# Softmax layers of a decoder: norm, projection and heads in one block, the first stacks built by the engines

## What was changed

In the three softmax layers the projection moves into the block of the heads. The sixfold stacks of groups 0 and 1 no longer go through DRAM: VectorE builds the keys' stack and GpSimd the queries', TensorE transposes them, and ScalarE (group 0) and VectorE (group 1) copy them into `heads_kT` and `heads_qT`. Batch 1's head norms or rotation are done by VectorE between the maxima of group 0; the turning and splitting of pairs 2 and 3 go to group 1. The first shifted queries are transposed after 3 maxima of group 1 instead of all that run ahead, and the exponential's table is loaded ahead of them. The constant rows that were set at the program's start are set by GpSimd in layer 0 instead, two of three buffers only.

```diff
-def softmax_heads(core, cfg, qk, v, attn):
+def softmax_attention(core, cfg, w, w_sem, qk, v, attn):
...
-            order = [("scores", 0, i) for i in range(S)] + [("scores", 1, i) for i in range(AHEAD)] + [("q2", 0, 0)]
+            order = [("scores", 0, i) for i in range(S)] + [("k", 1, 0), ("q", 1, 0)]
+            order += [("scores", 1, i) for i in range(BEFORE_Q2)] + [("q2", 0, 0)]
+            order += [("scores", 1, i) for i in range(BEFORE_Q2, AHEAD)]
             for g in range(GROUPS):
                 for u in range(1, U + 1):
                     order += [("scores", *step) for step in steps_at(g, u)]
+                    if g == 1 and u in TURN_AT:
+                        order.append(("turn", TURN_AT[u], 0))
...
+        def sum_squares(dve, link, b):
+
+            dve.wait_ge(evac.handle, evac.at(2 * TPB * (b + 1)))
+            squares = by_channel(scratch[:, :])
+            total = factor[:, few_of(b)].rearrange("p (x e) -> p x e", e=E)
+            link(dve.tensor_tensor(scratch[:, :], flat[:, of(b)], flat[:, of(b)], ALU.mult))
+            for half in (DH // 2, DH // 4):
+                link(dve.tensor_tensor(squares[:, :, 0:half, :], squares[:, :, 0:half, :],
+                                       squares[:, :, half:2 * half, :], ALU.add))
+            link(dve.tensor_tensor(total, squares[:, :, 0, :], squares[:, :, 1, :], ALU.add))
+            dve.tensor_scalar(norm2[:, few_of(b)], factor[:, few_of(b)], 1e-34, None, ALU.max)\
+               .then_inc(norm_in.handle, 1)
...
+        def finish_heads(dve, link, b, n):
+
+            if cfg.kind == "silu":
+                scale_heads(dve, link, b, n)
+            elif cfg.kind == "rope":
+                rotate(dve, link, b, n)
...
+        def stack_parts(engine, link, src, to, left, high, mid, low, done):
+
+            def places(at):
+                return to[:, :, at[1]:at[-1] + 1:max(1, at[-1] - at[1]) if len(at) == 3 else 1, :]
+
+            def thrice(at):
+                return spread(to[:, :, at[0], :], 2, len(at) - 1)
+
+            first, second = to[:, :, high[0], :], to[:, :, mid[0], :]
+            link(engine.tensor_copy(first.rearrange("p (t a) d -> p t a d", t=TPB), src))
+            engine.tensor_copy(places(high), thrice(high)).then_inc(done.handle, 1)
+            link(engine.tensor_tensor(left, src, first.rearrange("p (t a) d -> p t a d", t=TPB), ALU.subtract))
+            link(engine.tensor_copy(second.rearrange("p (t a) d -> p t a d", t=TPB), left))
+            engine.tensor_copy(places(mid), thrice(mid)).then_inc(done.handle, 1)
+            engine.tensor_tensor(to[:, :, low, :].rearrange("p (t a) d -> p t a d", t=TPB), left,
+                                 second.rearrange("p (t a) d -> p t a d", t=TPB), ALU.subtract).then_inc(done.handle, 1)
+            wait_ready(pool, p // 2)
+            stack_parts(pool, link, channels(p, 0, half), stack_of(stack[p % 2], half), rest[half][:, :, :, :],
+                        (1, 3, 5), (2, 4), 0, stack_q)
+
+        def stack_keys(dve, link, half):
+
+            stack_parts(dve, link, channels(0, 1, half), stack_of(key_stack, half), key_rest[half][:, :, :, :],
+                        (0, 1, 2), (3, 4), 5, stack_k)
...
         def turn(pe, p):
 
+            wait_ready(pe, p // 2)
+            if p == 1:
+                pe.wait_ge(evac.handle, evac.at(2 * (TPB + 1)))
+            else:
+                wait_emptied(pe, ("turn", p, 0))
             for t in range(TPB):
-                last = pe.transpose(core.bank[2 + p][:, t * P:(t + 1) * P], qk[:, p, t, :], core.ident)
-            last.then_inc(turned.handle, 1)
+                last = pe.transpose(turned_bank(p)[:, t * P:(t + 1) * P], qk[:, p, t, :], core.ident)
+            last.then_inc(turned.handle if p == 1 else ring_full.handle, 1)
+
+        def transpose_stacks(pe, out, a, g, done):
+
+            for pair in range(2):
+                for t in range(TPB):
+                    last = pe.transpose(out[:, pair, t * P:(t + 1) * P], a[:, t, g % 2, pair, :, :], core.ident_bf)
+            last.then_inc(done.handle, 1)
+
+        def first_T(pe):
+
+            pe.wait_ge(filled.handle, filled.at(5))
+            pe.wait_ge(stack_k.handle, stack_k.at(2 * STACKED))
+            transpose_stacks(pe, two_bytes(core.bank[6]), key_stack, 0, first_ps)
+            pe.wait_ge(stack_q.handle, stack_q.at(2 * STACKED))
+            transpose_stacks(pe, two_bytes(core.bank[7]), stack[0], 0, first_ps)
+
+        def second_T(pe):
+
+            for item, a in ((("k", 1, 0), key_stack), (("q", 1, 0), stack[0])):
+                wait_emptied(pe, item)
+                transpose_stacks(pe, two_bytes(ring_bank(item)), a, 1, ring_full)
...
             if i == 0:
-                p = g // 2
-                pe.wait_ge(laid_out[p % 3].handle, laid_out[p % 3].at((p // 3 + 1) * LAYOUTS * 16))
+                if g == 0:
+                    pe.wait_ge(first_copied.handle, first_copied.at(2))
+                elif g == 1:
+                    pe.wait_ge(second_copied.handle, second_copied.at(2))
+                else:
+                    pe.wait_ge(laid_out[g // 2 % 3].handle, laid_out[g // 2 % 3].at(LAYOUTS * 16))
...
+        def copy_first(act):
+            for n, to in enumerate((kT, qT)):
+                act.wait_ge(first_ps.handle, first_ps.at(n + 1))
+                act.copy(to[:, 0, 0, :, :], two_bytes(core.bank[6 + n])).then_inc(first_copied.handle, 1)
...
+                if g == 1 and u in TURN_AT:
+                    take_high(act, TURN_AT[u])
+                if g == 1 and u - 1 in TURN_AT:
+                    take_mid(act, TURN_AT[u - 1])
...
+        def take_rest(dve, p):
+            if p > 1:
+                wait_filled(dve, ("turn", p, 0))
+            dve.wait_ge(high_done.handle, high_done.at(p))
+            dve.tensor_tensor(remains[p % 2][:, :], turned_bank(p)[:, :], split[:, p % 2, 0, :], ALU.subtract)\
+               .then_inc(rest_done.handle, 1)
+
+        def take_low(dve, p):
+            dve.wait_ge(mid_done.handle, mid_done.at(p))
+            dve.tensor_tensor(split[:, p % 2, 2, :], remains[p % 2][:, :], split[:, p % 2, 1, :], ALU.subtract)\
+               .then_inc(low_done.handle, 1)
+
+        def copy_second(dve):
+            for item, to in ((("k", 1, 0), kT), (("q", 1, 0), qT)):
+                wait_filled(dve, item)
+                dve.tensor_copy(to[:, 0, 1, :, :], two_bytes(ring_bank(item))).then_inc(second_copied.handle, 1)
...
-        def vector_group(dve, g):
+        def vector_group(dve, link, g):
             for u in range(1, U + 1):
                 for step in steps_at(g, u):
                     maxima(dve, *step)
+                if g == 0 and u in (2, 4, 6):
+                    finish_heads(dve, link, 1, u // 2 - 1)
+                if g == 1 and u in TURN_AT:
+                    take_rest(dve, TURN_AT[u])
+                if g == 1 and u - 2 in TURN_AT:
+                    take_low(dve, TURN_AT[u - 2])
                 if u == 5 and g > 0:
                     finish(dve, g - 1)
...
             def _(sp):
-                for p in range(GROUPS // 2):
+                for p in range(1, GROUPS // 2):
                     for n, made in enumerate((high_done, mid_done, low_done)):
-                        sp.wait_ge(made.handle, made.at(p + 1))
+                        sp.wait_ge(made.handle, made.at(p))
                         store_part(sp, p, n)
-                    sp.wait_ge(parts_out.handle, parts_out.at(16 * 6 * (p + 1)))
+                    sp.wait_ge(parts_out.handle, parts_out.at(16 * 6 * p))
...
             def _(pool):
 
+                norm_gpsimd(core, pool)
                 link = Chain(pool, pool_chain)
+                pool.wait_ge(norm_done.handle, norm_done.at(BATCH))
+                if not core.tails_filled:
+                    for half in range(2):
+                        at = slice(half * STACK + STACK // 2, (half + 1) * STACK)
+                        for a, value in ((qT, 0.0), (kT, TWO_ONES)):
+                            link(pool.memset(a[at, 1:3, :, :, :].rearrange("p n g a s -> p (n g a s)").bitcast(F32), value))
+                tails = [a[:, :, :, :, :, SHIFT:STACK].rearrange("p t g a h c -> p (t g a h) c")
+                         for a in (*stack, key_stack)]
+                for a, value in zip(tails, (0.0, 0.0, 1.0)):
+                    pool.memset(a, value).then_inc(filled.handle, 1)
...
             @block.tensor
             def _(pe):
-                for p in range(GROUPS // 2):
-                    turn(pe, p)
+                norm_tensor(core, pe)
+                project(pe)
+                turn(pe, 1)
+                first_T(pe)
                 for i in range(S):
                     scores(pe, 0, i)
-                for i in range(AHEAD):
+                second_T(pe)
+                for i in range(BEFORE_Q2):
                     scores(pe, 1, i)
                 shifted_T(pe, 0)
```

(108 more changed lines are left out.)

158 lines of the change are left out of this document (104 added, 54 removed).

## What the kernel has to compute

```python
x = x + attn(layernorm(x))                 # x: (2, 512, 128) float32
# attn of layer 0
q = silu(x @ Wq.T); k = silu(x @ Wk.T); v = silu(x @ Wv.T)      # 16 heads of 8
r_q, r_k = norm(q), norm(k)                                    # per head
scores = einsum("bhnd,bhmd->bhnm", q / (r_q + 1e-6), k / (r_k + 1e-6))
scores = scores * (r_q * sq) * (r_k * sk)
probs = softmax(where(tril, scores, -inf))
out = einsum("bhnm,bhmd->bhnd", probs, v) @ Wo.T
```

## Baseline

| | |
|---|---|
| time, median of 3 runs | 1112.74 us (1111.33 to 1113.52) |
| profiled execution: time / span | 1105.84 us / 1104.1 us |
| mean granted TensorE clock | 0.828 |
| busy over the span: PE / VectorE / ScalarE / GpSimd | 68% / 56% / 43% / 31% |
| maxima (L1187, VectorE) | 320 in all, 183.3 us, mean 630 ns |
| exponentials (L1158, ScalarE) | 192 in all, 147.5 us, mean 814 ns |
| VectorE's idle time before the maxima | 67.2 us, of it 45.4 us waiting for the score matmuls |
| TensorE's idle time before the score matmuls (L1081) | 48.0 us, of it 39.1 us waiting for the DMA into `heads_kT` |
| constants, from issue to landing | 7.8 us |
| layer 3: last part split (L1263) to first copied shifted query (L1164), on ScalarE | 824.95 us to 842.87 us |

### Profiler output for the unedited kernel

One profiled execution on the slowest core, in us unless ns is written; L12 is line 12 of the kernel. 1 busy time (PEld: TensorE's weight loads), 2 busy tenths in 40 slices (PEclk: granted clock), 3 DMA queues, 4 the chain that ended last, 5 costly groups with the idle time before them and its releaser, 6 DMA issues. The chain is left out here.

```text
span 1104.1 us, 15088 instructions
## 1 busy us (share of the span) xinstructions
PE 747.5 (68%) x5170; PEld 442.3 (40%) x5170; DVE 613.5 (56%) x1514; ACT 477.9 (43%) x718; POOL 337.7 (31%) x658
## 2 busy tenths in 40 slices
PE   3179846699317778899983888863447986726660
PEld 1145423545103336667772122241224543526660
DVE  6667556520785544411123788557856755656673
ACT  2237713231029964332213277832233772308661
POOL 4327635200113202100004122120043762347563
PEclk9559987799658999799996599995566998958885
DMA  8240000000000000101102400000015000226732
GB/s 305 56 145 30 2 1 1 1 1 0 0 1 1 1 1 1 40 29 39 38 9 75 126 30 1 1 1 1 1 48 153 30 2 1 71 70 167 171 115 76
DMA packets 33484, 50.74 MB, mean 46 GB/s; under 512 B 4164, under 2 KB 22596, under 8 KB 33064
## 3 DMA queue, kind: packets, MB, share of 16 engines
q1 hardware_dynamic: 31432, 45.81, 13.2%
q0 software_dynamic: 1984, 4.07, 2.0%
HBM read 37.34 MB, written 12.52 MB: 45 GB/s over the span
## 5 line engine op out<-in xcount | busy, mean ns | idle before, releaser
L1187 DVE TENSOR_REDUCE l_attn_maxes<-psum 128x1 f32<-128x512 f32 (+2 forms) x320 | 183.3, 630 | 67.2 <-PE psum L1085 45.4
L1158 ACT ACTIVATE l_attn_probs<-psum 128x1024 f32<-128x1024 f32 (+1 forms) x192 | 147.5, 814 | 44.8 <-PE psum L1100 44.6
L1081 PE MATMUL psum<-heads_kT,heads_qT 64*128 64x512 bf16 (+3 forms) x384 | 108.1, 370 | 48.0 <-DMA heads_kT<-l_attn_stacks 39.1
L138 POOL TENSOR_TENSOR rstd<-var_eps,minus_half 128x4 f32<-128x4 f32 x24 | 24.7, 1027 | 271.8 <-DVE var_eps L124 271.8
L1118 PE MATMUL psum<-l_attn_probs,l_attn_v_now 128*32 128x512 f32 (+3 forms) x768 | 84.7, 513 | 9.8 <-POOL l_attn_probs L1034 8.3
L146 PE MATMUL psum<-constants,x_normed 128*128 128x128 f32 x96 | 30.1, 449 | 85.7 <-DVE x_normed L129 85.6
L1100 PE MATMUL psum<-l_attn_q2T,heads_kT 64*128 64x512 bf16 (+3 forms) x384 | 67.4, 347 | 10.3 <-ACT l_attn_probs L1158 5.7
L1984 DVE SCALAR_TENSOR_TENSOR l_ffn_acc<-psum,l_ffn_gates,l_ffn_acc 128x128 f32<-128x128 f32 x64 | 18.0, 344 | 92.7 <-PE psum L1967 92.7
L156 ACT COPY x_normed_T<-psum 128x512 f32<-128x512 f32 x24 | 14.1, 586 | 126.1 <-PE psum L146 126.1
L1034 POOL TENSOR_SCALAR_AFFINE_SELECT l_attn_probs<-l_attn_probs 128x256 f32<-128x256 f32 x128 | 51.0, 409 | 47.4 <-ACT l_attn_probs L1158 46.4
L1081 PEld LDWEIGHTS psum<-heads_kT,heads_qT 64*128 64x128 bf16 x384 | 32.2, 99 | 78.3 <-DMA heads_kT<-l_attn_stacks 39.9
(11 more groups left out here) (340 smaller groups left out, 1630.5 us busy)
## 6 DMA issues: line engine op xcount, KB each, us to landing
l_ffn_w_up<-in_l_up SPq DMA_DIRECT2D x31, 256.0 KB
l_attn_stacks<-l_attn_split SPq DMA_DIRECT2D x24, 192.0 KB, 3.4
heads_qT<-l_attn_stacks SPq DMA_DIRECT2D x24, 192.0 KB
heads_kT<-l_attn_stacks SPq DMA_DIRECT2D x24, 192.0 KB
l_ffn_w<-in_l_w SPq DMA_DIRECT2D x16, 256.0 KB, 2.7
l_ffn_w_down<-in_l_down SPq DMA_DIRECT2D x31, 129.0 KB, 4.1
l_attn_stacks<-l_attn_split SPq DMA_DIRECT2D x24, 128.0 KB, 3.6
constants<-in_consts SPq DMA_DIRECT2D x1, 1782.0 KB, 7.8
```

The costliest lines, as they stand in the source:

```text
L1081: last = pe.matmul(out, heads_of(qT, g, h // 2, half)[:, qt * P:(qt + 1) * P], heads_of(kT, g, h // 2, half)[:, 0:width], start=True, stop ...
L1158: act.activation(probs[(g * TPB + kt) % 3][:, 2 * pair:2 * pair + 2, q_from:SEQ], core.psum[:, b0:b0 + 2, 0:SEQ - q_from], ACT.Exp, scale= ...
L1187: dve.tensor_reduce(maxes[g % 2][:, qt, heads[0]:heads[-1] + 1:2], ring_bank(item)[:, 0:len(heads) * width].rearrange("p (h w) -> p h w", ...
```

## Measured

Change in run time: -2.3%.

The change takes the program from 1112.03 us (median of four) to 1086.95 us (median of four, 1083.54 to 1087.74): ratio 0.977, 95% interval 0.9743 to 0.9797, faster by 25.1 us.

The account below looks back on a forecast made before the run. TensorE's wait for stacks through DRAM was taken to bound each softmax layer's start, VectorE the rest. Net gains of 5, 6.5 and 4 us in layers 0, 2, 3 plus 4 at the start, near 19, gave 1093 us (1083 to 1104).

Parts of the forecast that it names:

- The main cause: Start of each softmax layer: TensorE waits for stacks through DRAM, 13.35 us in layer 0, 13.69 in layer 2; first pair's trip removed.
- The time of the first scores: Softmax layers: scores start earlier by 12.9 us in layer 0, 10.7 in layer 2, about 11.6 in layer 3.
- Building, transposing and copying the stacks: Before the first scores: building stacks on two engines, transposing and copying them takes an estimated 8 us.
- The start of the program: Before layer 0: VectorE's two fills end at 13.83 us, constants were due near 9; about 4 us fall away.
- What is given back: VectorE behind first scores: copies and split passes, 5.7 us together, plus 4 us of heads in layers 0 and 3; 2 absorbed.
- its own terms: Layer 2: two copies and five split passes, 5.7 us together, less about 2 us absorbed by idle time and table load.
- batch 1's heads: Layers 0 and 3, behind the first scores: this work costs VectorE 4 us in each layer.
- maxima already fill the groups: Masked group of 8.83 us: 12 maxima at 0.60 us each, with the output's division, nearly fill VectorE's time.
- the way to a slower program: Every layer: VectorE and GpSimd slow each other, pairs 2 and 3 come late from DRAM; 1118 us, slower 0.07.
- split passes: VectorE behind the first scores: five passes of 0.7 us each are given back.
- VectorE's two copies of the second group's stacks: VectorE behind the first scores: two copies of 1.1 us each are given back.

## Afterwards

### Why the prediction was right in sum, and wrong in what was given back

The forecast was 1093 us, range 1083 to 1104; measured were 1086.95 us.

**The main cause is the one that was forecast.** The first two groups' stacks no longer go through DRAM. Before, TensorE's matmuls stood idle for 12.95 us ahead of layer 0's first scores (its weight loads for 13.35 us), 13.69 us ahead of layer 2's and 12.42 us ahead of layer 3's; after, for 1.1 us each, with ScalarE's copy as the last thing awaited. With that one part undone and all else of the change kept, the waits were back at 14.1 to 14.7 us and the program took 1115.67 us, 28.7 us more than the changed kernel and a ratio of 1.005 (1.0026 to 1.0073) to the kernel before. One block for projection and heads, batch 0 first and the earlier shifted queries together give nothing without it: the earlier start of the program stayed, and the three layers took 2.6, 2.5 and 6.2 us longer than in the first profile of before. No run built the stacks with the engines and left out all the rest.

**The time of the first scores was forecast well, partly by luck.** Building, transposing and copying the stacks was estimated at 8 us and took 7.47 us in layer 0 (32.89 to 40.36 us). Within their layers the first scores came 13.6, 11.4 and 11.1 us earlier; 12.9, 10.7 and 11.6 were forecast. In layer 0 two things that the forecast lacked worked against each other. VectorE's passes over 1024 elements went over four elements apart before (2.02 us) and over neighbours after (1.22 us). And two of GpSimd's four fills of the constant rows, 1.80 us each, now lie beside VectorE's norm, whose eight passes took 5.10 us; with the fills moved to the start of the program they took 2.55 us.

**The start of the program** was to give about 4 us and gave 4.60 us up to layer 0's first transposed activations; behind that point the slowed norm took 2.6 back. Moving the fills undid that, but the program stayed at 1087.00 us. In layer 0's second group the granted clock of TensorE was then 0.50 over 10 us (the 1.2 GHz level), and the group took 4.0 us longer; the next group took 2.0 us less, and layer 0 kept 1.65 us, about as much as other stages lost in that profile.

**What is given back was sized right in sum and put down to the wrong cause.** The forecast let layers 0, 2 and 3 lose 7.9, 4.2 and 7.6 us of their earlier start (for layer 2 its own terms add up to 3.7). The largest single part in layers 0 and 3 was batch 1's heads, put at 4 us each, since VectorE was taken to have no idle time in a group. The layers lost 6.3, 5.6 and 10.4 us (earlier first scores less the gain of the layer, 7.3, 5.8 and 0.7 us, by the first profiles of either kernel), or 6.1, 5.6 and 7.7 us against the second profile of the kernel before. But batch 1's heads beside the first maxima cost little. A group's time is taken here as the interval between ScalarE's copies of its shifted queries (the queries with the maxima subtracted) and of the next group's. In layer 3 the first two groups took 23.84 us without that work and 25.05 us with it, 1.2 us for some 4 us of work, and in layer 0 0.5 us more. Done ahead of the first scores instead, it made the program 7.9 us slower (1094.85 us); by the profiles these two layers took 6.8 us longer. The step that failed is "maxima already fill the groups": its 0.60 us a maximum was read from layer 2, whose score rows are not cut by a mask. The 12 maxima of a masked group take 6.6 us before and after (runs of 1, 2, 3 and 6 of them in 0.69, 1.02, 1.62 and 3.23 us), the division of the output 0.54 us, so of 8.83 us some 1.7 us were free, and more in group 0, where nothing is divided and the start has waits.

**A large loss is the late second trip through DRAM,** which the forecast had named only as the way to a slower program. Pair 2, the stacks of groups 4 and 5, is turned in group 1, and the first scores with it are made in group 2. In the changed kernel TensorE waited 1.4 us for it in layer 0 and 2.3 us in layer 3, and group 2 took 10.65 and 13.03 us where later groups take 8.7 us. Behind the wait in layer 3 the granted clock was 0.50 from 848.3 to 851.7 us, which made the same 111 matmuls of group 2 1.5 us longer. With pair 2 started two steps earlier, one wait of 0.2 us was left, group 2 took 9.04 and 9.24 us, and the program took 1077.42 us, 9.5 us less. By the profiles 5.4 us of that lie in group 2, where the wait was, 2.2 us in group 1 of the three layers, where the moved passes come earlier, and 1.25 us in layer 3's projection, which the move does not touch and which ran less long at the lower clock.

**The rest given back** is maxima put off behind the first shifted queries, and split passes. The interval of group 0 in layer 2 was 15.37 us against 11.27 us before; with all the maxima taken ahead of the first shifted queries it was 11.51 us, the first copy came 4.15 us later, and the layer took the same. There VectorE does set the pace. Group 1 takes 3 to 4 us longer in all three layers. In layers 0 and 3 0.8 and 0.9 us of that is the last piece of batch 1's heads. VectorE's two copies of the second group's stacks, put at 1.1 us each, took 0.69 us. The four split passes that it does in group 1 sum to 2.7 to 2.9 us, and TensorE waits 1.2 to 1.3 us for one of them, but no run took those away alone, so this part is argued.

**The last 6.7 us of the gain are not seen in the first two profiles,** whose spans differ by 18.4 us. A second profile of the kernel before spanned 1110.2 us instead of 1104.1 us, with the waits for DRAM unchanged within 0.3 us and the excess in layer 3's attention (3.1 us) and the last feed-forward layer (2.0 us). In layer 3 the granted clock was 0.50 for longer in the second profile; why, and why the feed-forward layer varies (139.8 to 144.9 us in eight profiles), stays open.

### What to carry to other kernels

A small tensor that goes out to DRAM and back only to be laid out anew costs its whole trip wherever its consumer has nothing else to do; build the first pieces with the engines and let DRAM serve the later ones. Then look at the next consumer of the slow path: once the start is faster, the second trip is due earlier, and starting it two steps earlier took 9.5 us off the program here, 5.4 us of it in the groups that had waited. Before charging moved work to a busy engine, ask whether the group that receives it is a full one: a first group has waits that later ones lack.

### What the runs showed of the hardware

GpSimd's fills of 32 partitions by 2048 float32 (1.80 us each) doubled the time of VectorE's norm beside them, 5.10 instead of 2.55 us for eight passes of 128x128 float32. The four passes that were issued before the fills took 0.34 us each in either case; the last four took 1.7 to 1.9 us each, about the length of a fill, instead of 0.43 to 0.63 us. The Trainium skill, page "SBUF — State Buffer", section "Who interferes with whom", says that a VectorE operation in a mode that uses two ports and a GpSimd operation shut each other out for the whole instruction, and names tensor_scalar, the operation of the norm, among those that can enter such a mode; the two times agree with that.

TensorE's granted clock can take back a gain made elsewhere. With layer 0 starting its scores 3.4 us earlier, the clock was 0.50 between 66 and 76 us where the changed kernel had 1.00 in its second group; eight matmuls of the same shape (128x512) took 1.93 instead of 1.07 us. In both kernels TensorE had waited 1.29 us for VectorE in that group, so that wait alone does not tell them apart. A wait can cost more than its length in this way: in the changed kernel's layer 3, TensorE stood idle for 2.31 us, and behind that the clock was 0.50 from 848.3 to 851.7 us; behind layer 0's wait of 1.44 us it stayed at 1.00.

A 128x1024 float32 product of two operands took 2.02 us on VectorE with elements four apart and 1.22 us with neighbours.
